# The last batch in six parts by query tile, with reordered projections, evictions and key masks

### What does this kernel compute?

```python
xn = _layernorm(x)
y  = _layernorm(xn) * ln1_g + ln1_b          # inside the attention block
q, k, v = split(y @ in_proj_w.T + in_proj_b) # 16 heads of 8
attn = softmax(q @ k.T / sqrt(8) + causal_mask(rel_pos))
x1   = xn + (attn @ v) @ out_w.T + out_b
s    = x1 + relu((layernorm(x1) * ln2_g + ln2_b) @ w1.T + b1) @ w2.T + b2
r = sigmoid(xr @ W_r.T); ka = relu(xk @ W_k.T) ** 2     # xr, xk: mixes with the token before
g = silu(r * (ka @ W_v.T))
out = x + s * g
```

### Which lines change?

The 16 steps become 12, and batch 3 is taken in six parts of equal size: parts 0 to 3 are query tile 1 of one group each (4 heads, 128 queries, 256 keys), parts 4 and 5 query tile 0 of two groups each (4 heads, two squares of 128x128). Every part is turned in two units of four squares. Values are then weighed by query tile, and each query tile of batch 3 has its own chain from the weighed heads to the output, tile 1 first. Four filler products into an unused bank (`HOLD_PRODUCTS`) go. Work of batches 1 and 2 near the end has new places. In the steps before, `project_qk(1)` moves from the end of step 1 to the end of step 0 and makes the keys first; ScalarE's `queries(1)`, `keys(1)` move to step 1, `turned(2)` behind the evictions of step 2, `values(1)` from the middle of step 6 to the end of step 5; GpSimd's key masks of batches 2 and 3 move ahead of the subtraction of their step.

```diff
+PARTS = 6
+PART_UNITS = 2
+QUERY_ORDER = (1, 0)
+
 SQUARE = 32
 
 
 TURN_LAG = 1
 VALUE_LAG = 2
-CHAIN = 5
-
-
-THIRD_BY_VECTOR = (1, 4, 8, 11, 12)
+
+
+THIRD_BY_VECTOR = (1, 4, 8, 11)
...
-HOLD_PRODUCTS = 4
...
+        def part_tiles(m):
+
+            if m < GROUPS:
+                return [(m, 1, slice(0, SEQ))]
+            first = 2 * (m - GROUPS)
+            return [(first + w, 0, slice(w * TILE, (w + 1) * TILE)) for w in range(2)]
+
+        def part_score(m):
+
+            flat = score[:].rearrange("p a g s -> p (a g s)")
+            size = GROUP * SEQ
+            return flat[:, m % 3 * size:(m % 3 + 1) * size].rearrange("p (g s) -> p g s", g=GROUP)
+
+        def part_prob(m, i):
+            n = PART_UNITS * m + i
+            return prob[:, n // UNITS, n % UNITS]
...
-            for s in range(ALL_GROUPS):
+            for s in range(WHOLE_GROUPS):
+                if s in (6, 10):
+                    keys_apart(s // GROUPS + 1)
                 if s in (7, 11):
                     power2(s // GROUPS - 1)
                     norm2(s // GROUPS - 1)
-                if s < ALL_GROUPS - 1:
-                    less_max(s, 0, 2, s_less01)
-                else:
-                    less_max(s, 0, 1, s_less01)
-                    less_max(s, 3, 4, s_last3)
+                less_max(s)
                 if s == 0:
                     power(2, BATCHES, 3)
                 if s == 1:
@@ -423,29 +471,31 @@
                     keys_apart(1)
                 if s == 5:
                     square(0)
-                if s == 6:
-                    keys_apart(2)
                 if s == 7:
                     differences(1)
                 if s == 8:
                     without_down(0)
-                if s == 10:
-                    keys_apart(3)
                 if s == 11:
                     square(1)
-                if s == 12:
-                    without_down(1)
-                    finish(0)
-                if s == 14:
-                    finish(1)
-                if s in (5, 9, 13):
+                if s in (5, 9):
                     residual(s // GROUPS - 1)
+
+            part_less_max(0)
+            without_down(1)
+            finish(0)
+            part_less_max(1)
+            residual(LATE)
+            part_less_max(2)
+            finish(1)
+            part_less_max(3)
             power2(LATE)
             norm2(LATE)
+            part_less_max(4)
             residual(LAST)
+            part_less_max(5)
             without_down(LATE)
-            power2(LAST)
-            pool.wait_ge(s_xh2, LAST + TT)
+            for k, t in enumerate(QUERY_ORDER):
+                tile_power(k, t)
             without_down(LAST)
             finish(LATE)
...
-                if s == 2:
-                    queries(1)
-                    keys(1)
                 if s == 4:
                     turned(3)
                     turned0(3)
@@ -566,62 +642,65 @@
                 if s == 10:
                     queries(3)
                     keys(3)
-                if s == 12:
-                    tanh_r(1)
-                    take_middle(1)
-                if s == 13:
-                    hidden(1, 1)
                 if g >= 0:
                     exponentiate(g, 0)
-                    if s == 6:
-                        values(1)
                     if s == 10:
                         relu_k(1)
                     exponentiate(g, 1)
+                if s == 1:
+                    queries(1)
+                    keys(1)
                 if s == 8:
                     tanh_y(0)
-                if s == 14:
-                    tanh_y(1)
-                if s == ALL_GROUPS - 1:
-                    less_max(s, 1, s_last1)
                 if s not in THIRD_BY_VECTOR:
                     less_max(s, 2, s_less2)
                 if s == 1:
                     act.wait_ge(s_fill, 5)
                     values(0)
-                if s == 2:
-                    turned(2)
-                    turned0(2)
                 if s == 4:
                     relu_k(0)
                 if s == 8:
                     hidden(0, 0)
-                if s == 12:
-                    hidden(1, 0)
                 if g >= 0 and s % 2 == 0:
                     exponentiate(g, 2)
-                if s < ALL_GROUPS - 1:
-                    less_max(s, 3, s_less3)
+                less_max(s, 3, s_less3)
                 if s % 2 == 1:
                     exponentiate(g, 2)
-            for i in range(UNITS):
-                exponentiate(ALL_GROUPS - 1, i)
+                if s == 2:
+                    turned(2)
+                    turned0(2)
+                if s == 5:
+                    values(1)
+
+            g = WHOLE_GROUPS - 1
+            tanh_r(1)
+            take_middle(1)
+            exponentiate(g, 0)
+            exponentiate(g, 1)
+            part_less_max(0, 2)
+            hidden(1, 0)
+            exponentiate(g, 2)
+            part_less_max(0, 3)
+            hidden(1, 1)
+            for m in range(1, PARTS - 1):
+                part_exponentiate(m - 1, 0)
+                part_exponentiate(m - 1, 1)
+                part_less_max(m, 2)
+                part_less_max(m, 3)
+                if m == 2:
+                    tanh_y(1)
+            m = PARTS - 1
+            part_exponentiate(m - 1, 0)
+            part_exponentiate(m - 1, 1)
+            part_less_max(m, 2)
             take_middle(LATE)
+            part_exponentiate(m, 0)
+            part_exponentiate(m, 1)
             hidden(LATE, 0)
             hidden(LATE, 1)
...
+            for k, t in enumerate(QUERY_ORDER):
+                tile_middle(k, t)
+                tile_hidden(k, t)
...
+            for m in range(PARTS):
+                for j in range(GROUP):
+                    part_row_max(m, j)
+                if m == 0:
                     product(1)
-                if s == 15:
+                if m == 1:
+                    turn_heads(LATE, 1)
+                    normalise(LATE, 1)
+                    turn_back(LATE)
+                    gate_down(1)
+                if m == 3:
+                    middle_stats(LATE)
+                if m == 4:
                     gates(1)
-
-            turn_heads(LAST, 1)
-            normalise(LAST, 1)
-            turn_back(LAST)
-            middle_stats(LAST)
-            last_norm2()
+            part_less_max(PARTS - 1, 3)
+            tile_heads(0, QUERY_ORDER[0])
+            tile_stats(0, QUERY_ORDER[0])
+            tile_heads(1, QUERY_ORDER[1])
+            tile_norm(0, QUERY_ORDER[0])
+            tile_stats(1, QUERY_ORDER[1])
             gate_down(LATE)
...
+            tile_norm(1, QUERY_ORDER[1])
+            for k, t in enumerate(QUERY_ORDER):
+                tile_hidden(k, t)
+            for k, t in enumerate(QUERY_ORDER):
+                tile_out(k, t)
...
+                nc.tensor.matmul(k_source(b), weights(C_WK_ATT), xn1T[:, b], start=True, stop=True).then_inc(s_kaps, 1)
                 nc.tensor.matmul(q_source(b), weights(C_WQ), xn1T[:, b], start=True, stop=True).then_inc(s_qps, 1)
-                nc.tensor.matmul(k_source(b), weights(C_WK_ATT), xn1T[:, b], start=True, stop=True).then_inc(s_kaps, 1)
...
+            def turn_part(m, i):
+                ps = claim(f"psB{i}", (s_pprob, PART_UNITS * m + i + 1))
+                if i == 0:
+                    pe.wait_ge(s_pless01, m + 1)
+                elif m < PARTS - 1:
+                    pe.wait_ge(s_pless23, 2 * m + 2)
+                else:
+                    pe.wait_ge(s_pless23, 2 * m + 1)
+                    pe.wait_ge(s_pagain3, 1)
+                for n in range(GROUP):
+                    ins = turn(ps[:, n * TILE:(n + 1) * TILE],
+                               part_score(m)[:, 2 * i + n // 2, n % 2 * TILE:(n % 2 + 1) * TILE])
+                ins.then_inc(s_pturned, 1)
+
+            def weigh_tile(k, t, u):
+
+                ps = claim("psQ", (s_theads, k + 1)) if u == 0 else bank["psQ"]
+                pe.wait_ge(s_v, PAIRS)
+                for gg in range(2):
+                    m, first = (2 * u + gg, 0) if t else (GROUPS + u, gg * TILE)
+                    pe.wait_ge(s_pprob, PART_UNITS * (m + 1))
+                    for kt in range(t + 1):
+                        for j in range(GROUP):
+                            o = ps[ROWS * j:ROWS * (j + 1), 0:SEQ].rearrange("p (n u q) -> p n u q", u=2, q=SQUARE)
+                            at = j % 2 * SEQ + first + kt * TILE
+                            pr = part_prob(m, j // 2)[:, at:at + TILE].rearrange("p (n q) -> p n q", q=SQUARE)
+                            ins = nc.tensor.matmul(o[:, :, u], vst[:, LAST, kt, group_heads(2 * u + gg)[j], :], pr,
+                                                   start=(gg == 0 and kt == 0), stop=(gg == 1 and kt == t),
+                                                   skip_group_check=True)
+                ins.then_inc(s_tpv, 1)
...
                     turn_normed0(0)
```

(200 more changed lines are left out.)

122 lines of the change are left out of this document (59 added, 63 removed).

### What did one profiled run look like?

One profiled execution on the slowest core, in us unless ns is written; L12 is line 12 of the kernel. 1 busy time (PEld: TensorE's weight loads), 2 busy tenths in 40 slices (PEclk: granted clock), 3 DMA queues, 4 the chain that ended last, 5 costly groups with the idle time before them and its releaser, 6 DMA issues.

```text
span 100.5 us, 2787 instructions; the slowest of 8 cores (99.2 to 100.5 us)
## 1 busy us (share of the span) xinstructions
PE 90.4 (90%) x933; PEld 67.3 (67%) x933; DVE 76.9 (76%) x383; ACT 65.8 (65%) x149; POOL 66.9 (67%) x93
## 2 busy tenths in 40 slices
PE   5977897979999997998999999999999996999790
PEld 2334584756777776866765896889688654687680
DVE  4475959898896849998999799995886698066261
ACT  5023874999886938568997694579572996650520
POOL 7749867799341936997797098939770968922820
PEclk9999999999999999999999999999999999999999
DMA  2988995000000000000000000000020010000011
GB/s 59 145 157 279 303 355 207 22 0 0 0 10 0 0 0 10 0 0 0 3 7 0 0 0 10 0 0 0 3 55 0 0 55 0 7 3 0 0 52 52
DMA packets 3214, 4.51 MB, mean 45 GB/s; under 512 B 256, under 2 KB 2432, under 8 KB 3200
## 3 DMA queue, kind: packets, MB, share of 16 engines
q1 hardware_dynamic: 3200, 4.34, 15.7%
HBM read 3.81 MB, written 0.52 MB: 43 GB/s over the span
## 4 chain that ended last, share of the span: by engine, by line
PE 65%; DMA 10%; ACT 8%; DVE 7%; issue 4%; SPq 3%; DVEq 0%; ACTq 0%
PE psB L880 19%; DMA relA<-in_rel_qk 10%; PE psQ L1010 10%; PE psP L1049 6%; PE psS L968 5%; PE psS L971 5%; DVE score L694 5%; ACT prob L516 3%; ACT score L508 2%; PE psS L1040 2%; SPq L268 2%; PE psP L1040 2%; PE psQ L1040 2%; PE psP L931 2%; PE psS L1064 2%
## 5 line engine op out<-in xcount | busy, mean ns | idle before, releaser
L694 DVE CUSTOM_DVE_ANT_0 score<-psS,relA 128x128 f32<-128x128 f32 (+1 forms) x128 | 36.8, 352 | 7.1 <-PE psS L971 6.1
L344 POOL TENSOR_TENSOR score<-negmax,score 128x256 f32<-128x256 f32 (+2 forms) x34 | 26.1, 789 | 19.6 <-DVE negmax L694 19.6
L516 ACT ACTIVATE prob<-psB 128x512 f32<-128x512 f32 x48 | 27.4, 598 | 11.2 <-PE psB L880 11.0
L880 PE MATMUL psB<-cst,score 128*128 128x128 f32 x192 | 28.0, 280 | 2.2 <-ACT prob L516 1.9
L880 PEld LDWEIGHTS psB<-cst,score 128*128 128x128 f32 x192 | 20.7, 141 | 10.5 <-issue 6.0
L508 ACT ACTIVATE score<-score,negmax 128x128 f32<-128x128 f32 (+1 forms) x54 | 21.0, 453 | 3.6 <-DVE negmax L694 3.6
L968 PE MATMUL psS<-kM,qT 32*128 32x128 f32 x128 | 10.8, 321 | 2.0 <-DVE score L706 0.8
L1010 PE MATMUL psQ<-prob,vst 128*32 128x256 f32 (+1 forms) x256 | 12.1, 329 | 0.0
L971 PE MATMUL psS<-kM,qT 32*128 32x256 f32 x128 | 11.2, 384 | 0.0
L968 PEld LDWEIGHTS psS<-kM,qT 32*128 32x128 f32 x128 | 6.9, 183 | 6.1 <-issue 1.8
L694 DVE DVE_READ_ACCUMULATOR2_ANT negmax<- 128x1 f32 x128 | 10.5, 82 | 0.0
(11 more groups left out here) (129 smaller groups left out, 142.8 us busy)
## 6 DMA issues: line engine op xcount, KB each, us to landing
relA<-in_rel_qk SPq DMA_DIRECT2D x4, 512.0 KB, 10.3
cst<-in_consts SPq DMA_DIRECT2D x1, 704.0 KB, 10.4
xin<-in_x SPq DMA_DIRECT2D x4, 128.0 KB, 6.5
out<-yo SPq DMA_DIRECT2D x3, 128.0 KB, 1.9
cst<-in_consts SPq DMA_DIRECT2D x1, 256.0 KB, 9.7
cst<-in_consts SPq DMA_DIRECT2D x1, 200.5 KB, 4.5
out<-yo SPq DMA_DIRECT2D x2, 64.0 KB, 1.6
```

Source lines behind the costliest of these rows:

```text
L344: ins = nc.gpsimd.tensor_tensor(rows, top, rows, ALU.subtract)
L516: nc.scalar.activation(prob[:, g % HELD, i], bank[f"psB{i % 2}"][:], ACT.Exp).then_inc(s_prob, 1)
L694: ins = nc.vector.tensor_tensor_reduce(out=score[:, g % 2, j, keys], in0=bank[f"psS{j}"][:, keys], in1=relA[:, n % HEADS, SEQ - (t + 1) * ...
L880: return nc.tensor.transpose(dst, src, ident)
```

### How long did it take before?

| | us |
|---|---|
| median of 3 runs | 101.83 (101.72 to 102.94) |
| the profiled execution, slowest core by the device | 102.31 |
| its span in the trace (core 5, the slowest of 8; the others 99.2 and up) | 100.5 |
| TensorE busy in the span | 90.4 |
| VectorE busy | 76.9 |
| GpSimd busy | 66.9 |
| ScalarE busy | 65.8 |
| granted TensorE clock, mean of the core | 1.000 |

### What happened to the run time?

The kernel now needs 0.84% more time.

The changed kernel took 103.25 us (median of 20 executions, 102.26 to 106.53), the kernel before in the same series 102.12 us: a ratio of 1.0084, interval 1.0049 to 1.0119. It is about 0.9 us slower, where about 2 us less were forecast. Ratios leave out executions that are clearly longer than the fastest of the same kernel, most of those with a clock loss among them where a kernel rarely has one; medians and counts of cores take all executions.

A forecast was written before the change was run, and what follows sets the result against it. TensorE was taken to bound the kernel from the third step on. The terms -1.3 + 0.7 - 1.2 gave -1.8 us, with perhaps some tenths more from overlap: 99.7 us, range 97.9 to 101.6.

The forecast's parts named there:

- The tail's gain: Last batch: six even parts and tile 1's chain replace TensorE's idle time and fillers, about 1.3 of 2.5 us back.
- GpSimd's power and norm ahead of part 4: Last batch: GpSimd's power and norm of batch 2 precede part 4's subtraction, a new wait counted within the 1.3 us.
- The price of the small products: Weighing of values in the last batch: 32 additional instructions at 45 ns, half not shrinking with columns, cost 0.7 us.
- The early reorder: Steps before the last batch: moving ScalarE work off the chain wins 1.3 us, of which TensorE lets about 1.2 through.
- The prediction's way to the other side: Small products cost 1.4 us, in-order waits idle TensorE 0.6 us longer, the early 1.2 us is lost: 102.6 us, slower.

### Why was the prediction wrong?

**The main cause of the outcome** is a clock loss that the prediction didn't contain: it added up waits and work at an unchanged clock. Between the turns of parts 3 and 4, TensorE makes the scores of part 5 in 1.71 us (those of part 4 took 0.73), as VectorE is slow to free their banks, and then waits about 1.0 us in one piece for GpSimd's subtraction of part 4, which stands behind a second normalisation. In the profiled executions a core that fell to 1.2 GHz behind this wait took 38.1 us from the fifth weighing of values to TensorE's end, the others 36.5: 1.6 us more. Over 20 executions 62 of 160 cores had a mean clock below 0.99 (10% of cores in the kernel before), and these end at 100.6 us in the median, the others at 98.9. As the time is that of the slowest of 8 cores, and every execution had at least one, nearly every execution paid. With the wait filled by five idle products and nothing else changed, 10 of 80 cores were below 0.99 and the ratio to the kernel before went from 1.0084 to 0.9989; with the wait split in two of 0.4 us, 8 of 80 and 0.9973. With fillers at the later waits instead, the cores lost their clock as before (14 of 32). In the profiled executions 4 of 16 cores fell behind the wait in one piece, and none of 24 where it was filled, split or moved. Where the clock fell in executions without a trace isn't recorded; some cores of the filled and split kernels lost it in the first 25 us instead.

**The tail's gain, forecast as 1.3 us, was wrong in sign.** The step was that even parts and a chain for query tile 1 would give TensorE real work where it had idled or run fillers. From the fifth weighing to TensorE's end, at the full clock, the stretch went from 35.89 to 36.56 us: 0.67 us longer, with nearly equal busy time and 2.29 us idle instead of 1.71. The old waits for ScalarE went (0.69, 0.25 and 0.53 us), and so did the fillers, but three new ones came, 0.96 us for GpSimd, 0.56 us for VectorE's turned heads and 0.70 us for ScalarE's eviction, the last where a wait of 0.53 us and the fillers had stood. The prediction did name GpSimd's power and norm ahead of part 4, but charged it only as a discount on the gain, and didn't ask what a wait in one piece does to the clock. Putting GpSimd's subtraction ahead of its normalisation, alone or with VectorE's gate product moved, moved these waits and left the stretch at 36.6 to 36.8 us; which engine's order would shorten it is open.

**The price of the small products was too high.** 0.7 us were forecast for the additional 32 instructions, from 45 ns each; 32 instructions of 128 columns took 1.01 us (32 ns each), and all the weighing of the last batch 0.15 us more.

**The early reorder, forecast as 1.2 us, agreed in size.** Alone on the kernel before it gave 101.02 and 101.32 us, a ratio of 0.9881 (0.9815 to 0.9946), about 1.2 us, on two executions. The trace of the whole change shows a part of it: between the second and third weighing TensorE's idle 0.74 us went, and the stretch fell from 10.34 to 9.41 us; the stretch before it grew by 0.36 us, and from the first to the fifth weighing 0.73 us were won. The rest lies ahead of the first weighing, which starts at 22.4 us in the median of the cores instead of 23.1; as this start differs by over a us between cores, the trace doesn't settle it.

So the sum was -1.2 from the reorder, +0.7 from the parts at the full clock, and +1.0 to 1.1 from the clock (the step from 0.998, the mean of the filled and the split wait, to 1.0084). That makes +0.5 to 0.6; measured are +0.9 us, and the rest is within the intervals. Of the 2.7 us between the forecast of -1.8 and these +0.9, some 1.3 are the parts at the full clock (forecast -1.3 + 0.7, measured +0.67) and about 1.0 the clock. The price of the clock is the less certain of the two. By the medians of all executions the changed kernel stood 1.1 us above the kernel before, 0.5 above with the wait filled and 0.3 below with it split, so it is 0.6 to 1.4 us. Within the changed kernel's executions the slowest core ends at 101.4 us and the slowest at its full clock at 99.3, in the medians; the filled kernel got back only a part of these 2.1 us, since its cores at the full clock end later (the slowest at 100.25), for a reason that stays open.

The prediction's way to the other side, 102.6 us, came near the size of the time, in part by luck. Its waits came as stated (TensorE idle 0.6 us longer than before), but the small products cost 0.15 us instead of 1.4, the early gain wasn't lost, and the clock isn't in it. Its terms don't give its figure either: 1.4 and 0.6 us with the early gain lost make 103.8 us, and 102.6 only with that gain kept.

### What carries over to other kernels?

Look at the granted clock of every core, not only of the slowest: a loss that hit some four cores in ten was in each of the 20 executions on eight cores. When work is cut into smaller parts that hand over between engines, find the longest single wait that TensorE gets; here it was worth filling or splitting, even though that shortened nothing at the full clock. And measure two changes in one kernel apart: here one gained about 1.2 us and the other hid it.

### What was not expected of the hardware?

Behind a wait of about 1.0 us, which followed 1.71 us of slow scores, TensorE fell from 2.4 to 1.2 GHz on 4 of the 16 cores of two profiled executions and not on the others; with two waits of 0.41 and 0.42 us at the same place it fell there on none of 8.

VectorE's gate product (128x512, both inputs in SBUF) took 0.69 us in the kernel before, and 1.19 us in the changed one where GpSimd's subtraction of part 4 ran beside it. That subtraction took 1.63 us there, while the equally large one of part 5 took 1.18. With GpSimd's subtraction put ahead of its normalisation, the subtraction began 0.7 us ahead of the product and took 1.18 us, the product still 1.05. The Trainium skill, "SBUF — State Buffer", section "SBUF: two separate sides", says that VectorE instructions with two SBUF inputs and GpSimd instructions that read SBUF share one pair of ports and shut each other out. The lengthening on both sides agrees. So some 0.45 us of TensorE's wait of 0.96 us may be due to this meeting, an estimate from 1.63 and 1.18 us; no run kept the two apart and left the rest as it was.
